# Interleaving the stacked rows of Q and K, and moving loads and moves in SyncE's queue

## The diff under test

The rows of a slot no longer lie next to each other. Row `index` of slot `slot` goes to partition `index * 6 + slot`, for Q and K alike, so the sum over the 96 rows is the same sum in another order. In SyncE's list, the eight loads of the field (924 KB and some small ones) now stand ahead of the first moves, the late loads stand ahead of the second half of batch 1's moves, and within each part K's moves stand first and wait for K's cast alone, Q's moves after them for Q's.

```diff
             def stack(n, b, which):
 
                 att, slot_of = ATT[n], b % 2
                 for part in which:
-                    sp.wait_ge((high, mid)[part][n], 2 * (b + 1))
                     if part == 0:
                         at_least(sp, t_mm[n], SCORES[n] * (b - 1))
-                    for _, slot, name in (move for move in STACK if move[0] == part):
-                        sp.dma_start(att[name][slot_of][slot * HD:(slot + 1) * HD, :, :],
-                                     att["part"][b % len(att["part"])][:, "QK".index(name), part, :]
-                                     ).then_inc(stacked[n][slot_of], 16)
+                    for c, name in enumerate("KQ"):
+                        sp.wait_ge((high, mid)[part][n], 2 * b + c + 1)
+                        for _, slot, _ in (move for move in STACK if move[0] == part and move[2] == name):
+                            sp.dma_start(att[name][slot_of][slot:SHIFT:SLOTS, :, :],
+                                         att["part"][b % len(att["part"])][:, "QK".index(name), part, :]
+                                         ).then_inc(stacked[n][slot_of], 16)
...
             load(FIRST_LOADS)
+            load(FIELD_LOADS)
             stack("A", 0, (0, 1))
             stack("A", 1, (0,))
-            load(FIELD_LOADS)
+            load(LATE_LOADS)
             stack("A", 1, (1,))
-            load(LATE_LOADS)
...
                     if part == 2:
-                        pool.dma_start(att[name][b % 2][slot * HD:(slot + 1) * HD, :, :],
+                        pool.dma_start(att[name][b % 2][slot:SHIFT:SLOTS, :, :],
                                        att["part"][b % len(att["part"])][:, "QK".index(name), part, :]
                                        ).then_inc(low_in[n][b % 2], 16)
```

## What the kernel has to compute

```python
# layer A
q, k, v = split_heads(x @ Wqkv.T + bqkv)                  # 16 heads of 16
attn = softmax(q @ k.T / sqrt(16))
mod = attn * coh; mod = mod / (mod.sum(-1) + 1e-8)
fp = layernorm(relu(cs @ We1.T + be1) @ We2.T + be2)      # the field
fa = softmax(fp @ pe.T)
mod = (1 - 0.21) * mod + 0.21 * fa
a = (mod @ v) @ Wout.T + bout
# layer B
q, k, v = split(a @ in_proj_w.T + in_proj_b)
scores = where(mask, -inf, q @ k.T * 16 ** -0.5)          # causal
x = x + (softmax(scores) @ v) @ out_proj_w.T + out_proj_b
# last layer: quaternion rotation, FFT, sparse complex weights, inverse FFT
x = x + linear(x)
```

## Baseline

| | |
|---|---|
| time, median of 3 runs | 454.4 us (452.9 to 454.89) |
| profiled execution, its own time | 454.71 us |
| span of the profile | 452.9 us |
| TensorE (PE) busy | 375.2 us, 83% |
| VectorE (DVE) busy | 297.8 us, 66% |
| ScalarE (ACT) busy | 220.7 us, 49% |
| GpSimd (POOL) busy | 165.2 us, 36% |
| hardware DMA queue q1 | 31268 packets, 28.80 MB, 45.8% of the 16 DMA engines' span |
| chain of waits, shares of the span | PE 58%, DVE 19%, DMA 8%, issue 5%, ACT 4%, SyncE's queue 4% |
| largest single DMA piece of the chain | w_bout<-bout_in, 4% |

### One profiled run, no edit

The page is one execution under the profiler, slowest core; times in us unless marked ns, Lnnn a source line. Parts: engine busy times, 40 slices in busy tenths (PEclk is TensorE's granted clock), DMA queues, the critical chain, the costliest instruction groups (busy, mean ns, idle before and its releaser), DMA issues.

```text
span 452.9 us, 7780 instructions
## 1 busy us (share of the span) xinstructions
PE 375.2 (83%) x2922; PEld 257.4 (57%) x2930; DVE 297.8 (66%) x601; ACT 220.7 (49%) x446; POOL 165.2 (36%) x254
## 2 busy tenths in 40 slices
PE   4840964999998799899989999998989898959853
PEld 3710712768666465667766766776657554636432
DVE  7220285896458756968887796878788655576550
ACT  2610000650384177487657747765845685604630
POOL 1760000230243145363626455462703444713630
PEclk9975565999999899999999999999999998996986
DMA  7699900009096596948668493938661092390010
GB/s 239 82 113 262 224 1 13 1 18 123 4 146 89 61 116 80 123 58 98 95 94 103 53 165 53 123 63 129 78 75 50 5 141 55 49 139 2 3 46 23
DMA packets 34360, 38.46 MB, mean 85 GB/s; under 512 B 6988, under 2 KB 29900, under 8 KB 34324
## 3 DMA queue, kind: packets, MB, share of 16 engines
q1 hardware_dynamic: 31268, 28.80, 45.8%
q0 software_dynamic: 3056, 9.18, 11.0%
HBM read 9.35 MB, written 2.10 MB: 25 GB/s over the span
## 4 chain that ended last, share of the span: by engine, by line
PE 58%; DVE 19%; DMA 8%; issue 5%; ACT 4%; SPq 4%; POOL 0%; ACTq 0%; DVEq 0%; POOLq 0%
PE side L987 13%; PE weighed L1194 9%; PE scoreT L1156 6%; PE side L1108 6%; PE score L1126 5%; PE side L976 5%; PE scoreT L976 4%; DMA w_bout<-bout_in 4%; DVE nmaxB L787 4%; SPq L252 3%; PE scoreT L1174 3%; PE score L1142 3%; DVE invA L839 3%; DVE nmaxA L787 2%; DMA QB<-partB 2%
## 5 line engine op out<-in xcount | busy, mean ns | idle before, releaser
L474 ACT ACTIVATE prob<-scoreT 128x512 f32<-128x512 f32 x224 | 131.0, 599 | 125.7 <-PE scoreT L1174 68.9
L787 DVE TENSOR_REDUCE nmaxA<-score 128x2 f32<-128x512 f32 x128 | 85.8, 685 | 65.7 <-PE score L1126 64.7
L787 DVE TENSOR_REDUCE nmaxB<-score 128x2 f32<-128x512 f32 (+1 forms) x96 | 65.2, 684 | 25.3 <-PE score L1142 24.3
L338 POOL TENSOR_SCALAR_AFFINE_SELECT prob<-prob 128x256 f32<-128x256 f32 (+1 forms) x96 | 45.9, 485 | 83.3 <-ACT prob L474 82.0
L1126 PE MATMUL score<-KA,QA 96*128 96x256 bf16 x256 | 51.6, 286 | 9.9 <-DVE nmaxA L787 6.4
L1156 PE MATMUL scoreT<-QA,KA 98*128 98x256 bf16 x256 | 49.3, 276 | 6.7 <-DMA QA<-shiftA 4.0
L987 PE MATMUL side<-oA,w2qk 128*128 128x256 f32 x128 | 35.3, 402 | 9.8 <-DVE oA L869 9.6
L1142 PE MATMUL score<-KB,QB 96*128 96x128 bf16 (+1 forms) x256 | 38.6, 254 | 3.0 <-DMA QB<-partB 1.9
L987 PE MATMUL side<-x,w_wqk 128*128 128x256 f32 x128 | 35.6, 413 | 6.5 <-DMA x<-xT_in 6.5
L1156 PEld LDWEIGHTS scoreT<-QA,KA 98*128 98x128 bf16 x256 | 21.9, 98 | 32.1 <-issue 14.9
L1174 PE MATMUL scoreT<-QB,KB 98*128 98x256 bf16 (+1 forms) x256 | 37.9, 253 | 2.1 <-ACT prob L474 1.7
(11 more groups left out here) (175 smaller groups left out, 608.5 us busy)
## 6 DMA issues: line engine op xcount, KB each, us to landing
KA<-partA SPq DMA_DIRECT2D x40, 128.0 KB, 7.0
QA<-partA SPq DMA_DIRECT2D x40, 128.0 KB, 7.0
KB<-partB SPq DMA_DIRECT2D x40, 128.0 KB, 5.4
QB<-partB SPq DMA_DIRECT2D x40, 128.0 KB, 5.8
x<-xT_in POOLq DMA_DIRECT2D x8, 256.0 KB, 15.4
xres<-xo_in POOLq DMA_DIRECT2D x6, 256.0 KB, 7.9
y_out_dram<-ybuf POOLq DMA_DIRECT2D x5, 256.0 KB, 6.0
QA<-partA POOLq DMA_DIRECT2D x8, 128.0 KB, 5.5
```

The source lines that it names most:

```text
L338: pool.affine_select(out=block, in_=block, compare_op=ALU.is_ge, fill=0.0, base=0, pattern=[[0, 2 if i < 4 else 4], [1, P]], channel_multi ...
L474: act.activation(prob[unit % 2][:, at:at + 2 * S], scoreT[k % 2][:], ACT.Exp, scale=SCALE).then_inc(t_exp[n], 1)
L787: dve.tensor_reduce(to, score[k % 2][:].rearrange("p (h s) -> p h s", s=cols), AX.X, ALU.max, negate=True).then_inc(s_max[n], 1)
```

## Timing with the edit

Change in run time: -5.1%.

The changed kernel takes 430.96 us (median of 4 runs, 428.1 to 433.07) against 454.21 us before. The ratio is 0.9487, with a 95% interval of 0.9417 to 0.9557: 23 us less. The profiled execution took 433.07 us, the longest of the four, with a span of 431.3 us, 21.6 us less than the span before.

What follows compares the result with a forecast made beforehand. The prediction took the set-up to be bound by one late transfer, `bout`, queued behind sixteen moves. Its sum was 454.4 - 14 - 2 - 2 = about 436.5 us, range 431 to 443.

Steps and rivals of the forecast that it cites:

- The wait for `bout`: Set-up: `bout`, issued early from the queue's hole, is there before the first stack, so TensorE's 13.97 us wait goes.
- a hole of the queue: Set-up, SyncE's queue idle from 7.60 to 14.39 us: the field's eight issues end near 12 us, delaying no move.
- The first stack: Set-up: despite the field's bytes ahead, K's earlier moves bring it 1 to 4 us earlier, of at most 3.48 us.
- should not run slower: Set-up, first stack: moves spread over more partitions were expected to be no slower; no gain of their own was named.
- The clock behind the gap: After the set-up's gap, clock 0.56 for 31 us: a shorter gap may give back 1 to 3 us.
- Behind the set-up: Everything later has over ten microseconds of slack and moves up whole; earlier or quicker moves give 0 to 1 us.
- the steady stretch: From 130 to 400 us TensorE is busy 248.22 of 270 us, so quicker moves find no large wait.
- The way to a slower kernel: Rows six apart make packets 1.6 times as long; steady stretch grows some 16 us, kernel ends near 462 us; slower 0.06.

## Review

### Why the prediction had the direction right and the size too small

The forecast was 436.5 us with a range of 431 to 443; the kernel takes 430.96 us. Its terms were 14 us for the wait for `bout`, 2 us for the first stack, 2 us for the clock and nothing for all that lies behind the set-up; 23.3 us came. The wait it named was the right one. The step that failed is the last one: the tail of the kernel gave 4.0 us.

The traces below are of the execution of 433.07 us, whose span is 21.6 us shorter than before. The other 1.7 us of the median stand in no trace of the changed kernel.

**Main cause.** In the set-up TensorE stood still twice, 3.48 us for the first stack (the first batch's Q and K in their 96 rows) and 13.97 us for the vector `bout`, whose load stood behind sixteen moves in SyncE's queue and landed 18.7 us after its issue. Six loads of x of 256 KB each, issued by GpSimd from 25.54 us on, were in flight too; they were so as well with the rows' stride alone, where `bout` landed in 7.1 us. In the changed kernel both waits are gone, and TensorE reaches its first product with `bout` at 26.94 us instead of 45.05 us: 18.1 of the 21.6 us of the span. Two parts of the change do this, and each alone brings more than half of what both bring: with the loads moved alone the kernel took 438.37 us, with the rows' stride alone 440.96 us, with both 428.36 us, against 454.5 us.

**The wait for `bout`, put at 14 us: right.** The first product with `bout` comes 18.11 us sooner and the pair of scores ahead of it 3.76 us, which leaves 14.35 us. The reason given, that the field's loads fit into a hole of the queue and hold back no move, holds but for 0.4 us: their issues end at 11.72 us, K's cast had ended at 11.30 us, and K's first move goes out at 11.76 us.

**The first stack, put at 2 us: too small, 3.76 us.** The first pair of scores starts at 26.71 us instead of 30.47 us; 0.2 us of that had come in front of the wait. The prediction gave the stride no gain of its own ("should not run slower") and looked to K's earlier start. The runs show that the moves became nearly twice as fast: a packet of the queue takes 59 ns of its engine instead of 106 ns in the mean, a move lands in 2.5 to 3.9 us instead of 5.4 to 7.0 us. With the stride alone the 3.48 us wait is gone; with the loads moved alone it stays at 3.42 us. The rate had been there to read: in a stretch from 15 to 28 us before, all DMA engines were busy and moved 119 GB/s; in the changed kernel from 16 to 22 us they moved 215 GB/s. The Trainium skill ("SBUF — State Buffer", section "Door 1: The DMA port swizzle") says that DMA bandwidth depends on how many of 16 ports the partitions reach, with four neighbours to a port. By that map 16 neighbouring rows reach 4 ports and rows two apart reach 8; its ceiling of 435 GB/s would give, as an estimate, 109 and 218 GB/s. The traces have 119 GB/s for neighbouring rows and 225 GB/s for rows two apart (from 16 to 22 us), so the trace agrees with the doubling; both figures lie above the estimates, by 9% and 3%, and other transfers ran in these stretches too. The same map gives rows six apart 13 ports, and at 215 GB/s they were no faster than rows two apart. So the ports are a likely reason and not a shown one, and what binds the moves at 215 to 225 GB/s no run here shows.

**The clock behind the gap, put at 2 us: a wash at 0.5 us.** The stretch up to the first transposed score gave 2.16 us, as forecast, and the next one took 1.62 us back. The forecast counted the one and not the other. From 37.2 to 56.9 us the changed kernel's granted clock was 0.55, as low as in that stage before the change, and full speed came back later: four products of a projection took 1.9 us up to 62 us, 5 us into the next stage, and before the change only until 80 us, 3 us into it. That the set-up's sum came out near the forecast, 18 us against 18.65 us, is in part luck: the term of the stack was 1.8 us too small and that of the clock 1.5 us too large.

**Behind the set-up, put at 0 to 1 us: the step that failed, 4.0 us.** The prediction looked at the steady stretch, where it was right that quicker moves buy nothing: equal work takes 270.6 us after the change and 270 us before. It gave the rest 0 to 1 us and did not price the tail, where TensorE waited 1.93 us for the last stack of layer B right behind a wait for VectorE of 1.65 us, and then ran 10.65 us at a clock of 0.69 instead of 1.00. The passage from the transpose behind the wait for VectorE to the first product of the last layer shrank from 14.84 to 10.87 us. With the stride in layer B alone, which touches nothing of the set-up, the kernel took 450.69 us against 454.37 us, with the wait gone, the clock at 1.00 and the passage at 10.86 us. With only K's moves put first, the passage took 10.87 us as well. Where the wait stayed, with the loads moved alone, it was 14.23 us long.

**The third part, K's moves behind K's own cast.** The prediction counted it only inside the first stack. Alone it brought 6.9 us (447.5 us); on top of the other two parts it brought nothing that the runs show (430.96 us with it, 428.36 us without, with overlapping intervals). The waits that it shortens, for the first stack and in the tail, the other two have already removed.

**The way to a slower kernel**, packets 1.6 times as long through the stride, did not come: they are 0.56 times as long. Its price did not add up either: 16 us on top of 436.5 us are 452.5 us, and the rest up to the 462 us named, put down to late stacks, was read from no row.

**What stays open.** Between 95 and 387 us the changed kernel lost 1.0 us of its gain, all of it in one stretch of equal work that ran at a mean granted clock of 0.83 instead of 0.91 (19.58 instead of 18.58 us); why the clock stayed low for longer there is not shown. Nor is it settled by which way the spacing of the rows quickens the moves, and what limits them once the rows lie apart.

### What to carry to other kernels

A small load behind a queue of bulky moves can cost the wait of the backlog, as `bout` did with 18.7 us: look in the queue's timeline for what a needed transfer stands behind, and for holes where it could go. Where the DMA engines are fully busy at a rate far below that of other stretches of the same trace (before, 119 GB/s from 15 to 28 us against 228 GB/s from 31 to 45 us), ask which partitions the rows go to before moving anything in time. And price a short wait by its stretch: 1.9 us of idle time in the tail went along with 4.0 us of time, since the clock was lower behind it, and two different edits, the stride and K's earlier moves, removed the same wait, so their single gains must not be added.

### What the runs showed of the hardware

- With each move's 16 rows of 8 KB sent to neighbouring partitions a packet of the queue took 106 ns of an engine's time in the mean, with partitions two apart 60 ns and six apart 59 ns, the number and the bytes of the packets being the same (31268, 28.80 MB).
- In the tail, the granted clock fell in both kernels whose trace has the wait of 1.8 to 1.9 us right behind one of 1.65 us (0.69 and 0.73 in the 10 us after it), and stayed at 1.00 in the six whose trace has the wait of 1.65 us alone. The passage took 14.84 and 14.23 us in the two, and 10.86 to 10.88 us in the six.
- In the set-up of the changed kernel TensorE's clock fell though it was busy without a pause; it had just run sixteen products with one column and was at eight more. Table by stretch, same columns:

```profile
22.00:27.00 5.00, 5.00 (x18) 2.10 (x16) 2.14 (x4) 1.41 (x4) 4.92 (x9) 1.00 1.12 212
27.00:29.00 2.00, 2.00 (x21) 2.00 (x20) 0.92 (x2) 0.28 (x1) 2.00 (x5) 1.00 1.05 302
29.00:34.50 5.50, 5.50 (x20) 3.38 (x20) 1.76 (x5) 0.00 (x0) 0.76 (x2) 0.50 1.06 314
```

  With the rows six apart and the loads moved, but Q and K waited for together as before, the same products stood 0.7 us later, and the clock stayed at 1.00 until 33 us, as that kernel's table shows:

```profile
27.00:33.00 6.00, 6.00 (x43) 4.62 (x41) 2.43 (x6) 0.47 (x1) 3.46 (x7) 1.00 1.03 315
```

  That kernel reached its first transposed score at 55.15 us, the changed one at 56.93 us. Whether the same difference lies behind the spread of 5 us between executions of the changed kernel is not shown; its mean clock goes along with it: 0.941 in those of 433.07 and 432.66 us, 0.952 and 0.957 in those of 429.25 and 428.1 us.
